# A quantised feed-forward block by Strassen-Winograd products: shared zeros and scales, other places for codes and units, and four sums per pair on GpSimd

## The diff under test

It does five things. Zeros and scales of the down weights: rows of the inner dimension are dealt out to partitions in another order, so that two neighbouring loads of codes use the same zeros and scales; they come in five phases per half of the output, the first two of 512 KB each, the next three replacing 16 partitions (64 KB) each, and the four loads of the tail have a set of 512 KB of their own. Two landing places of codes are added where the scales stood. Units of W get a third landing place, and their loads and those of x and of gate and up are put in another order. T3 is made from an f32 copy of C12 that ScalarE evicts, in one VectorE operation of 512 columns per block, instead of two of 1024 per two blocks. S1 is formed ahead of the other sums, some joins are moved ahead, and the four sums of the hidden blocks go from VectorE to GpSimd.

```diff
-LOADS = (*((0, kp, (0, 1)) for kp in range(8)), (0, 8, (0,)), (0, 9, (0,)), (0, FULL, (0,)),
-         (0, 8, (1,)), (0, 9, (1,)), (0, MIXED, (1,)),
-         *((1, kp, (0, 1)) for kp in range(PAIRS)), (1, FULL, (0,)), (1, MIXED, (1,)))
-
-STAGE = (0, 1, 0, 1, 0, 1, 0, 3, 2, 1, 0, 2, 1, 0, *((2, 1, 0) * 4))
-USED_AT = (-5, -4, -3, -2, -1, 1, 3, 5, 7, 9, 11, 13, 15, 17, 19, 21, 23, 25, 27, 29, 31, 33, 35, 37, 39, 40)
-EARLY_LOADS = 9
+LOADS = tuple((mh, *codes) for mh in range(2) for codes in
+              (*((kp, (0, 1)) for kp in range(PAIRS)), (FULL, (0,)), (MIXED, (1,))))
+MH_LOADS = PAIRS + 2
+
+CODES = (0, 1, 0, 1, 0, 1, *(2, 3, 0, 1) * 5)[:2 * MH_LOADS]
+
+LAST_SUMS = 14
+OWN = (PAIRS, PAIRS + 1, MH_LOADS + PAIRS, MH_LOADS + PAIRS + 1)
+USED_AT = (-5, -4, -3, -2, -1, 1, 3, 5, 7, 9, 11, 16, 18, 21, 24, 27, 29, 31, 34, 37, 40, 43, 46, 48)
+EARLY_LOADS = 8
+
+PHASES = PAIRS // 2
+SWITCH = 8
+STILL = P - SWITCH * (PHASES - 1)
...
         def w_stage(u):
-            return u if u < 2 else 2 + u % 2
+            return u if u < 2 else 2 + (u - 2) % 3
...
-            def load_down(i):
+            def load_codes(i):
 
                 mh, codes, _ = LOADS[i]
                 before = load_before(i)
                 if before is not None:
                     sp.wait_ge(d_scaled, before + 1)
-                sp.dma_start(codes_of(i), dq[mh, codes, :, :]).then_inc(d_in[STAGE[i]], 16)
-                sp.dma_start(scales_of(i), dsz[mh, codes, :, :].unsqueeze(1).broadcast_to([4, P // 4, D]))\
-                    .then_inc(d_in[STAGE[i]], 16)
+                sp.dma_start(codes_of(i), dq[mh, codes, :, :]).then_inc(d_in[CODES[i]], 16)
+
+            def load_own(n):
+
+                if n > 0:
+                    sp.wait_ge(d_scaled, OWN[n - 1] + 1)
+                mh, codes, _ = LOADS[OWN[n]]
+                sp.dma_start(scales_of(OWN[n]), dsz_last[mh, codes - PAIRS, :, :]).then_inc(own_in, 16)
+
+            def load_scales(phase):
+
+                if phase > 1:
+                    sp.wait_ge(d_scaled, last_load(phase - 2) + 1)
+                mh, at = divmod(phase, PHASES)
+                rows = slice(0, P) if at < 2 else slice(STILL + (at - 2) * SWITCH, STILL + at * SWITCH)
+                sp.dma_start(shared_scales(phase)[rows, :], dsz[mh, at, rows, :]).then_inc(z_in[phase % 2], 16)
...
+                    load_w(h, 2)
                     load_b(h, 0)
                 else:
                     sp.wait_ge(joined, HALVES * PAIRS * 2 + 2)
                     sp.wait_ge(hf_done, event(0, PAIRS, 3))
-                load_w(h, 2)
                 load_w(h, 3)
+                load_w(h, 4)
                 if h > 0:
                     inner_stored(0, KP)
-                    sums_stored(0)
+                    sp.wait_ge(h_sum, KP * 4)
                 load_x(h, 1, 0)
+                sp.wait_ge(u_lo, unit(h, 0, 2) + 1)
+                load_w(h, 5)
                 load_x(h, 1, 1)
                 if h > 0:
                     sp.wait_ge(b_lo, h * 2 * 2 + 2)
-                for t in range(2):
-                    sp.wait_ge(u_lo, unit(h, 0, t) + 1)
-                    load_gate_up(t, t)
+                load_gate_up(0, 0)
+                sp.wait_ge(u_lo, unit(h, 0, 3) + 1)
+                load_w(h, 6)
...
         def _(pool):
...
+            def sum_h(h, kp, i):
+
+                g = h * KP + kp
+                b11, b22, b12, b21 = (hf[e] for e in ((0, 1, 2, 3) if kp < PAIRS else (3, 1, 2, 0)))
+                if kp == 0:
+                    pool.wait_ge(late_lo, (h + 1) * 4)
+                if g > 0:
+                    pool.wait_ge(t_out[i], g * 16)
+                if i in (1, 3):
+                    pool.wait_ge(h_sum, g * 4 + (1 if i == 1 else 3))
+                one, other = ((b12, b11), (b22, h_made(0)), (b22, b12), (b21, h_made(1)))[i]
+                pool.tensor_tensor(h_made(i), one, other, ALU.subtract).then_inc(h_sum, 1)
...
+            for h in range(HALVES):
+                for kp in range(KP):
+                    sums_h(h, kp)
+                    last_sum_h(h, kp)
...
+            def keep_c12(h, i):
+
+                k = i // 2
+                act.wait_ge(c_mm, unit(h, 1, i) + 1)
+                act.wait_ge(x_lo, h * 8 + 8)
+                act.activation(zz[:, 4 + k, :], ps[:, COND_BANKS[i % 4], :], ACT.Identity, bias=bcol[:, k:k + 1])\
+                    .then_inc(c12_kept, 1)
...
-                dve.wait_ge(c_mm, unit(h, 1, i) + 1)
+                dve.wait_ge(c12_kept, h * MB + k + 1)
...
-                dve.scalar_tensor_tensor(dst, ps[:, COND_BANKS[i % 4], :], bcol[:, k:k + 1], f(t_part(B11, 0, q0, q1)),
-                                         op0=ALU.add, op1=ALU.subtract).then_inc(t_half, 1)
+                dve.tensor_tensor(dst, zz[:, 4 + k, :], f(t_part(B11, 0, q0, q1)), ALU.subtract).then_inc(t_half, 1)
...
-            def make_t3(h, q):
-                dst, t2 = late_raw(T3, q), late_raw(T4, q)
-                q0, q1 = q * D, (q + 1) * D
-                dve.wait_ge(t_made, h * KT + 4 * (q + 1))
-                dve.tensor_tensor(dst, t2, f(t_part(B11, 0, q0, q1)), ALU.subtract).then_inc(late_half, 1)
-                dve.wait_ge(late_half, h * 4 + 2 * q + 1)
-                dve.tensor_tensor(dst, dst, f(t_part(B11, 1, q0, q1)), ALU.subtract).then_inc(late_made, 1)
+            def make_t3(h, i):
+
+                k = i // 2
+                dve.wait_ge(c_mm, unit(h, 1, i) + 1)
+                dve.scalar_tensor_tensor(zz[:, 4 + k, :], ps[:, COND_BANKS[i % 4], :], bcol[:, MB + k:MB + k + 1],
+                                         zz[:, 4 + k, :], op0=ALU.add, op1=ALU.subtract).then_inc(t3_made, 1)
...
                         weights(h, j + 1, 2)
+                        sum_s1(h, j + 1)
+                        if j == 1:
+                            join(h, j, 1)
                         sums(h, j + 1)
-                        low_op(h, j + 1, 0)
                         if j > 0:
+                            low_op(h, j + 1, 0)
                             hidden_psum(h, j, 0, BANK_A[1], 3)
+                            if j > 1:
+                                join(h, j, 1)
                         low_op(h, j + 1, 1)
                         weights(h, j + 1, 3)
-                        if j > 0:
-                            join(h, j, 1)
                         low_op(h, j + 1, 2)
                         hidden_joined(h, j, 1)
                         join(h, j, 2)
                         low_op(h, j + 1, 3)
                         hidden_joined(h, j, 2)
                         sum_s4(h, j + 1)
-                        sums_h(h, j)
```

More of the change, by code:

```diff
@@ L66 @@
 KP = PAIRS + 1
-MIXED, FULL = PAIRS, PAIRS + 1
+FULL, MIXED = PAIRS, PAIRS + 1
 D_A11, D_A12, D_S1, D_S2, D_S4, D_S3, D_A22 = range(OPS)
@@ L109, in load_before, with phase_of, last_load @@
 def load_before(i):
-    return max((v for v in range(i) if STAGE[v] == STAGE[i]), default=None)
+    return max((v for v in range(i) if CODES[v] == CODES[i]), default=None)
+def phase_of(i):
+    mh, codes, _ = LOADS[i]
+    return mh * PHASES + codes // 2 if codes < PAIRS else None
+def last_load(phase):
+    return phase // PHASES * MH_LOADS + phase % PHASES * 2 + 1
 def load_of(mh, kp, block):
@@ L180, in build @@
         araw = sb("araw", [P, 2, KT * R], F32, 217 * KB)
+        wx = sb("wx", [P, D], F32, 218 * KB)
         bcol = sb("bcol", [P, KT], F32, 222 * KB)
@@ L197, in build @@
         x_in = [sem(f"x_in{t}") for t in range(6)]
-        w_in = [sem(f"w_in{q}") for q in range(4)]
+        w_in = [sem(f"w_in{q}") for q in range(5)]
         gu_in = [sem(f"gu_in{t}") for t in range(2)]
         d_in = [sem(f"d_in{t}") for t in range(4)]
+        z_in = [sem(f"z_in{t}") for t in range(2)]
+        own_in = sem("own_in")
         k_in = [sem(f"k_in{t}") for t in range(LAND)]
@@ L227, in build @@
         late_half, late_made = sem("late_half"), sem("late_made")
+        t3_made, c12_kept = sem("t3_made"), sem("c12_kept")
         joined, hf_done, evicted = sem("joined"), sem("hf_done"), sem("evicted")
@@ L270, in w_raw @@
                 return f(raw[:, u, :])
-            q = 2 * (u % 2)
+            if w_stage(u) == 2:
+                return wx[:, :]
+            q = 2 * (w_stage(u) - 3)
             return zz[:, q:q + 2, :].rearrange("p s n -> p (s n)")
         def w_landed(h, u):
-            return (h + 1) * 16 if u < 2 else (h * (KT - 1) + (u - 2) // 2 + 1) * 16
+            per_half = len(range(w_stage(u), HALF_UNITS, 3)) if u > 1 else 1
+            return (h * per_half + (u - 2) // 3 + 1 if u > 1 else h + 1) * 16
         def unit_slot(u):
@@ L315, in wd_block @@
                 return wd2[:, 2 * (kp - 5) + block, :]
-            if kp == 7:
-                return wd[:, block, :]
-            return wd[:, 2 + kp - 8, :] if block == 0 else (wd[:, 5, :], zz[:, 8, :], zz[:, 9, :])[kp - 8]
+            return wd[:, 2 * (kp - 7) + block, :] if kp < PAIRS else zz[:, 8 + block, :]
```

(138 more changed lines are left out.)

22 lines of the change are left out of this document (7 added, 15 removed).

## What the kernel has to compute

```python
def reference(x, itok, W, b, lora_As, lora_Bs, gate_q, up_q, down_q, ...scales and zeros):
    # x: (8, 256, 1024) f32; W: (1024, 1024); lora rank 16; inter = 2752
    c = einsum('bti,oi->bto', x, W) + b
    c = c + 2.0 * einsum('btr,bro->bto', einsum('bti,bir->btr', x, lora_As[itok]), lora_Bs[itok])
    # dequantize: two nibbles of a code, high one first, (w - zero) * scale,
    # with one zero and one scale for each row and each group of 64 columns
    Wg, Wu, Wd = dequantize(gate_q, ...), dequantize(up_q, ...), dequantize(down_q, ...)
    g, u = einsum('bsh,ih->bsi', c, Wg), einsum('bsh,ih->bsi', c, Wu)
    return x + einsum('bsi,hi->bsh', silu(g) * u, Wd)
```

## Baseline

| what | before |
|---|---|
| time, median of 3 runs | 1572.59 us (1567.32 to 1575.51) |
| time of the profiled execution | 1573.51 us |
| its span in the trace | 1571.6 us |
| mean granted TensorE clock | 0.974 |
| TensorE matmul busy | 1484.5 us (94%), 6454 matmuls |
| VectorE busy | 1122.9 us (71%) |
| ScalarE busy | 532.9 us (34%) |
| GpSimd busy | 1.4 us |
| memory read, written | 133.70 MB, 48.76 MB |

### Its profile

The page is one execution under the profiler, slowest core; times in us unless marked ns, Lnnn a source line. Parts: engine busy times, 40 slices in busy tenths (PEclk is TensorE's granted clock), DMA queues, the critical chain, the costliest instruction groups (busy, mean ns, idle before and its releaser), DMA issues.

```text
span 1571.6 us, 16979 instructions
## 1 busy us (share of the span) xinstructions
PE 1484.5 (94%) x6454; PEld 1218.3 (78%) x6454; DVE 1122.9 (71%) x1337; ACT 532.9 (34%) x781; POOL 1.4 (0%) x6
## 2 busy tenths in 40 slices
PE   6999999999999988999999999998777789999998
PEld 5788778888888877877888888887666668888887
DVE  3668998888887456799888888876557664446442
ACT  3434333333333333333333333332222135334331
POOL 0000000000000000000000000000000000000000
PEclk8999999999999999999999999999888999999999
DMA  7530222222223363203222222335565553334553
GB/s 199 143 121 1 74 96 98 89 87 88 87 89 109 128 215 96 88 21 120 88 87 88 87 88 87 121 99 174 164 196 164 188 180 100 95 98 150 168 186 114
DMA packets 77320, 183.56 MB, mean 117 GB/s; under 512 B 8376, under 2 KB 9400, under 8 KB 76216
## 3 DMA queue, kind: packets, MB, share of 16 engines
q1 hardware_dynamic: 53048, 134.77, 28.5%
q10 hardware_dynamic: 24192, 47.72, 8.2%
HBM read 133.70 MB, written 48.76 MB: 116 GB/s over the span
## 4 chain that ended last, share of the span: by engine, by line
PE 41%; DMA 8%; DVE 2%; SPq 1%; issue 0%; ACT 0%; DVEq 0%; ACTq 0%
PE ps L1470 7%; PE ps L1471 7%; PE ps L1472 7%; PE ps L1595 6%; PE ps L1596 6%; PE ps L1597 6%; DMA raw<-dsz 5%; DMA land<-hsp 4%; SPq L402 0%; DVE Wr L918 0%; DVE wd L1196 0%; SPq L401 0%; SPq L410 0%; DVE wd L1198 0%; DVE T L918 0%
## 5 line engine op out<-in xcount | busy, mean ns | idle before, releaser
L1470 PE MATMUL ps<-T,Wr 128*128 128x512 f32 x1208 | 472.1, 391 | 10.5 <-DVE zz L1147 6.5
L1471 PE MATMUL ps<-T,Wr 128*128 128x512 f32 x1208 | 471.1, 390 | 0.0
L1472 PE MATMUL ps<-T,Wr 128*128 128x512 f32 x1208 | 470.9, 390 | 0.0
L1595 PE MATMUL ps<-Wr,T 128*128 128x512 f32 x616 | 249.1, 404 | 43.0 <-DVE Wr L918 43.0
L1470 PEld LDWEIGHTS ps<-T,Wr 128*128 128x128 f32 x1208 | 227.5, 188 | 60.1 <-issue 7.9
L1471 PEld LDWEIGHTS ps<-T,Wr 128*128 128x128 f32 x1208 | 227.6, 188 | 47.1
L1472 PEld LDWEIGHTS ps<-T,Wr 128*128 128x128 f32 x1208 | 227.4, 188 | 47.2
L1596 PE MATMUL ps<-Wr,T 128*128 128x512 f32 x616 | 246.9, 401 | 0.0
L1597 PE MATMUL ps<-Wr,T 128*128 128x512 f32 x616 | 246.1, 400 | 0.0
L561 ACT ACTIVATE Wr<-buf 128x1024 fp32r<-128x1024 f32 (+1 forms) x157 | 159.2, 1019 | 209.9 <-PE ps L1472 162.5
L918 DVE TENSOR_TENSOR Wr<-land,Wr 128x512 fp32r<-128x512 f32 x154 | 105.7, 690 | 169.0 <-ACT Wr L561 168.8
(11 more groups left out here) (109 smaller groups left out, 1110.3 us busy)
## 6 DMA issues: line engine op xcount, KB each, us to landing
land<-hsp SPq DMA_DIRECT2D x154, 256.0 KB, 2.8
raw<-guq SPq DMA_DIRECT2D x44, 512.0 KB, 4.0
hsp<-t2f ACTq DMA_DIRECT2D x88, 256.0 KB, 4.3
hsp<-zz ACTq DMA_DIRECT2D x66, 256.0 KB, 2.7
zz<-wT SPq DMA_DIRECT2D x28, 512.0 KB, 3.7
sz<-gusz SPq DMA_DIRECT2D x44, 256.0 KB, 4.5
outgo<-xT SPq DMA_DIRECT2D x8, 1024.0 KB, 5.1
outT<-outgo ACTq DMA_DIRECT2D x14, 512.0 KB, 4.1
```

Of the source, the lines that this page charges most:

```text
L1470: pe.matmul(o, wh, th, start=(first and k == 0), stop=False, skip_group_check=True)
L1471: pe.matmul(o, wh, tl, start=False, stop=False, skip_group_check=True)
L1472: i = pe.matmul(o, wl, th, start=False, stop=(k == MB - 1), skip_group_check=True)
L1595: pe.matmul(ps[:, bank, :], wh, th, start=first, stop=False, skip_group_check=True)
```

## Forecast, written ahead of the run

The prediction took TensorE to bound the kernel, with gains only where it starves. From 1572.6 us it took 45 us (35 down stage, perhaps 8 start and half, 2 edges), giving about 1528 us, range 1500 to 1558 us.

## Timing with the edit

New time over old: 0.9385, so faster.

The kernel takes 1474.11 us after the change (median of four runs, 1473.43 to 1474.56) against 1569.97 us before (median of four as well): a ratio of 0.9385, with a 95% interval of 0.9355 to 0.9415. The profiled execution's span is 1472.1 us and its mean granted clock 0.995.

The account below looks back on a forecast made before the run.

Parts of the forecast that it names:

- The price by bytes: Down stage, 1095 to 1300 us: 9 MB of loads saved, worth some 54 us at 176 GB/s.
- The discount: Down stage: not all comes back, with one queue still shared and VectorE near its limit; 35 us counted.
- The start and the half: Start and between halves: some 30 us lost; third landing place and earlier units of W return perhaps 8 us.
- That TensorE never waits for VectorE in the inner stage: Stretch the sums leave: TensorE never waits for VectorE; sums, T3 and joins worth 2 us at the edges.
- The sums on GpSimd: Sums leaving VectorE, 58 us in all: with T3 and the joins, worth 2 us at the edges.
- the fear that went with them: GpSimd's sums stop VectorE: 42 us per pair against TensorE's 38, about 1610 us; 0.08 for slower by over 0.5%.

## Review

### Why the prediction was wrong

**The main cause.** Of the 99.5 us between the two traces, 64 us lie in the down stage, and one part of the change, alone, wins all of them: zeros and scales are read from 128 rows instead of four. With only that done to the kernel before, and as many bytes in each load, the down stage fell from 490.3 to 426.0 us, exactly its length after the whole change, and the kernel from 1573.3 to 1511.1 us. Before, the source of such a load was four rows, each spread over 32 partitions, and the load ran, by the packets, on four of the 16 DMA engines: there were hardly ever more than four of its 4 KB packets under way at once, and the DMA share fell to 0.26 in such stretches. Its 128 packets of 159 ns then take 5.1 us on these four (an estimate from the packet times). The blocks of hidden sums behind it landed 13.2 us after their issue, against 4.6 us with loads from 128 rows, and one cycle took 7.3 to 8.0 us where TensorE needed 5.4. That the blocks waited for their own part on the same four engines fits the counts (exactly four packets, of 4 KB and 2 KB together, under way for 36.7 of 80 us); the trace does not name the engines. The Trainium skill states the rule in "DMA: Bandwidth & Descriptors", section "Why a DMA increments its semaphore by 16 and not by 1": a transfer uses the largest number of engines up to 16 that divides the size of the slowest dimension on both sides, and here these are four rows on one side and 128 partitions on the other, so four. This case's traces agree: about four packets at once from four rows, 16 and more from 128 rows.

**The price by bytes was the step that failed.** The prediction found the right place (66 us lost to starvation between 1095 and 1300 us; 64 were won) and the right part of the change, but priced it as the 9 MB saved (9.6 MB by the traces) at the 176 GB/s of that stretch, 54 us. What was won did not come from the bytes: with 8 MB of them put back into the kernel after, from 128 rows, it took 1475.2 us instead of 1474.1 us. That 54 us lie near the 64 us won is luck. The 176 GB/s were no limit but the result of loads on four engines; with these loads from 128 rows, the kernel before moved 259 GB/s over 70 us while TensorE was kept full. What fewer bytes would have won from four rows was not run. A mean DMA share of 0.57 with TensorE starved was the sign that something other than bandwidth bound it.

**The discount was the second error.** From the 54 us the prediction counted 35, because one queue remained and VectorE would be near its limit. Neither bound: VectorE was busy 154 of 205 us in the early down stage after the change, and TensorE did 899 matmuls there, nearly the full rate. With the 128 rows alone done to the kernel before, all loads stayed in that one queue and VectorE was busy 64 of 70 us in the densest stretch, and TensorE still did 309 matmuls there at the full clock.

**The start and the half were put at 8 us and won 19 us** (6.3 and 13.0). That the third place for units of W does most of it was right, the size was not: with two places again the kernel after took 1486.9 us, 12.8 us more. TensorE's waits for units had been 16.3 us in all, against 1.8 us after, with a lower clock behind them; the prediction took a quarter of its 30 us without asking which loads those waits were for. The wait before (us in total, times, longest):

```profile
PE ps L1442 <- DVE Wr L918: 16.3, 7, 5.4
```

**That TensorE never waits for VectorE in the inner stage was wrong at its edge**, where the prediction allowed 2 us for T3 and the joins: the two inner stages won 15 us. The row it stood on, from 800 to 1000 us, lies behind the first pairs, in which VectorE is behind with its work. There it was busy nearly without a gap, and TensorE waited 2.0 and 3.2 us per half, the second time for a join; behind that wait the granted clock was 0.85 on the mean of 10 us. The two waits before (us in total, times, longest):

```profile
PE ps L1470 <- DVE Wr L918: 4.0, 2, 2.0
PE ps L1470 <- DVE zz L1147: 6.5, 2, 3.2
```

The stretch around the second wait in the first half; window (us): PE, PEld, DVE, ACT, POOL busy (xcount), granted clock, DMA share, GB/s:

```profile
200.00:210.00 10.00, 6.76 (x25) 5.20 (x24) 9.86 (x12) 2.06 (x3) 0.00 (x0) 0.85 0.22 67
```

With the joins alone put back to their places of before, the kernel after took 1482.0 us, 7.9 us more. The rest of the 15 us was not isolated.

**The sums on GpSimd were rightly given nothing, and the fear that went with them was too large.** One sum takes 1.77 us there (684 ns on VectorE), and VectorE's other operations stretch beside it, but nearly all of this is off TensorE's path (it waited 1.3 us for VectorE at the start of the down stage): with the sums back on VectorE the kernel took 1471.8 us against 1474.1 us, and neither inner stage changed. The feared 42 us of VectorE per pair did not come; from 800 to 1000 us, about five pairs, VectorE was busy 175.0 us with the sums on GpSimd and 170.7 us with them on VectorE.

### What to carry to other kernels

Where TensorE starves on transfers while the mean DMA share is near a half, look at the share in stretches of a microsecond or two and at the shape of each transfer before pricing bytes: a share that swings to a quarter was here a transfer on few engines, and 512 KB from 128 stored rows cost far less here than 512 KB from four rows spread in the load. Count the clock with a wait: a wait of 2.9 us cost about 4.5 us of matmuls here. Price a stage by its own first steps, not by its quiet middle: here the waits sat in the first pairs, where the operands of the stage before are still being made.

### What the hardware showed that was not expected

GpSimd's two-input sums slow VectorE's operations that run beside them, and are slowed too (one sum takes 1.28 us at the least and 2.28 us at the most). In the first steps of the down stage after the change, VectorE's instructions in order of time and GpSimd's at that moment (start us, us, what):

```profile
1053.99 1.51 DVE L1259 TENSOR_SCALAR wd<-raw 128x512 int32<-128x512 int32 x1
1055.42 1.50 DVE L1260 TENSOR_SCALAR wd<-raw 128x512 int32<-128x512 int32 x1
1056.96 2.22 DVE L1269 TENSOR_TENSOR wd<-wd,raw 128x1024 f32<-128x1024 int32 x1
1059.22 1.22 DVE L1271 TENSOR_TENSOR wd<-wd,raw 128x1024 f32<-128x1024 f32 x1
```

```profile
1052.22 2.99 POOL L614 TENSOR_TENSOR t2f<-zz 128x512 f32<-128x512 f32 x2 [33.17 <-DVE zz L1196]
1055.18 1.46 POOL L614 TENSOR_TENSOR t2f<-zz,t2f 128x512 f32<-128x512 f32 x1
1056.81 1.29 POOL L614 TENSOR_TENSOR t2f<-zz,t2f 128x512 f32<-128x512 f32 x1 [0.17 <-POOL t2f L614]
```

The two unpacking operations took 1.5 us each beside the sums, and the centring, which takes the zeros off the codes, 2.22 us; the scaling just behind, when GpSimd was done, took 1.22 us. With the sums on VectorE the same operations at the same place took 0.42, 0.42, 1.23 and 1.22 us:

```profile
1054.22 0.42 DVE L1254 TENSOR_SCALAR wd<-raw 128x512 int32<-128x512 int32 x1
1054.56 0.42 DVE L1255 TENSOR_SCALAR wd<-raw 128x512 int32<-128x512 int32 x1
1055.02 1.23 DVE L1264 TENSOR_TENSOR wd<-wd,raw 128x1024 f32<-128x1024 int32 x1
```

The Trainium skill, "GPSIMD Engine Reference", section "Key points", says that GpSimd shares its SBUF interfaces with VectorE and contends with VectorE instructions that have two SBUF inputs or run in a 2-port perf mode. The centring, with two inputs, agrees. The unpacking has one input and was slowed most, over three times; whether it runs in that mode no run here shows. Over the stretch from 800 to 1000 us, 20 sums of 35.9 us on GpSimd saved VectorE 13.2 us of sums and cost it about 18 us in other operations (175.0 us busy against 170.7 with the sums on VectorE).
